# Every other key tile of the second attention's value product split into high and low parts

## What was changed

For key tiles 0, 2, 4 and 6 of each image ScalarE copies the probabilities into `p_hi` (rounded to the one-pass type), GpSimd subtracts to make `p_lo`, and VectorE makes `xs_hi` and `xs_lo`. TensorE multiplies high by high, high by low and low by high, each in one pass. These tiles have one buffer for each of the four parts, and one `xs` is left for the odd tiles. The exponential of an even tile waits for the low part of the even tile before instead of for that tile's value product. GpSimd's order is new, and the experts of an image are added one image earlier.

```diff
-    xs = [sb(f"xs{i}", [P, P]) for i in (0, 1)]
+    p_hi, p_lo = (sb(n, [P, SEQ], F32R) for n in ("p_hi", "p_lo"))
+    xs_hi, xs_lo = (sb(n, [P, P], F32R) for n in ("xs_hi", "xs_lo"))
+    xs = sb("xs", [P, P])
...
+        def low_probs(u, kt):
+
+            pool.wait_ge(S["p_hi"], TPB // 2 * u + kt // 2 + 1)
+            need(pool, S["av"], 8 * u + kt - 1)
+            pool.tensor_tensor(p_lo[:, :], prob[0][:, :], p_hi[:, :].bitcast(F32), ALU.subtract).then_inc(S["p_lo"], 1)
+
+        add_experts(1)
         for u in range(B):
-            if u + 1 < B:
-                add_experts(u + 1)
+            low_probs(u, 0)
+            low_probs(u, 2)
             if u + 1 < B:
                 normal_x(u + 1)
+            low_probs(u, 4)
             if u > 0:
                 normal_f(u - 1)
+            if u + 2 < B:
+                add_experts(u + 2)
+            low_probs(u, 6)
...
             if kt == 0:
                 need(pe, S["aT"], 2 * u)
-            pe.wait_ge(S["exp"], 8 * u + kt + 1)
             pe.wait_ge(S["xs"], 8 * u + kt + 1)
-            for hf in halves:
-                mm = pe.matmul(half(ps_a, hf), xs[kt % 2][:, :], half(prob[kt % 2], hf),
-                               start=(kt == 0), stop=(kt == TPB - 1))
+            if kt % 2 == 0:
+                pe.wait_ge(S["p_lo"], TPB // 2 * u + kt // 2 + 1)
+                for hf in halves:
+                    pe.matmul(half(ps_a, hf), xs_hi[:, :], half(p_hi, hf), start=(kt == 0), stop=False)
+                    pe.matmul(half(ps_a, hf), xs_hi[:, :], half(p_lo, hf), start=False, stop=False)
+                    mm = pe.matmul(half(ps_a, hf), xs_lo[:, :], half(p_hi, hf), start=False, stop=False)
+            else:
+                pe.wait_ge(S["exp"], 8 * u + kt + 1)
+                for hf in halves:
+                    mm = pe.matmul(half(ps_a, hf), xs[:, :], half(prob[1], hf), start=False, stop=(kt == TPB - 1))
             mm.then_inc(S["av"], 1)
...
         def exp(u, kt):
-            need(act, S["av"], 8 * u + kt - 1)
+            if kt % 2 == 0:
+                need(act, S["p_lo"], TPB // 2 * u + kt // 2)
+            else:
+                need(act, S["av"], 8 * u + kt - 1)
             act.wait_ge(S["top"], 8 * u + kt + 1)
             act.activation(prob[kt % 2][:, :], ps_s[kt % 2][:, :], ACT.Exp, bias=top_n[:, kt:kt + 1],
                            accum_out=sum_s[:, kt:kt + 1]).then_inc(S["exp"], 1)
+            if kt % 2 == 0:
+                act.wait_ge(S["exp"], 8 * u + kt + 1)
+                need(act, S["av"], 8 * u + kt - 1)
+                act.activation(p_hi[:, :], prob[0][:, :], ACT.Copy).then_inc(S["p_hi"], 1)
...
             need(dve, S["av"], 8 * u + kt - 1)
-            dve.tensor_scalar(xs[kt % 2][:, :], xn[u % 2][:, kt, :], inv_s[:, kt:kt + 1], None,
-                              ALU.mult).then_inc(S["xs"], 1)
+            if kt % 2 == 0:
+                dve.tensor_scalar(xs_hi[:, :], xn[u % 2][:, kt, :], inv_s[:, kt:kt + 1], None,
+                                  ALU.mult).then_inc(S["xs_hi"], 1)
+                dve.wait_ge(S["xs_hi"], TPB // 2 * u + kt // 2 + 1)
+                dve.scalar_tensor_tensor(xs_lo[:, :], xn[u % 2][:, kt, :], inv_s[:, kt:kt + 1],
+                                         xs_hi[:, :].bitcast(F32), ALU.mult, ALU.subtract).then_inc(S["xs"], 1)
+            else:
+                dve.tensor_scalar(xs[:, :], xn[u % 2][:, kt, :], inv_s[:, kt:kt + 1], None,
+                                  ALU.mult).then_inc(S["xs"], 1)
```

More of the change, by code:

```diff
@@ L1269, in phase3 @@
              "st rs nm xc xn x_ps x_hi x_lo k_ps k_hi k_lo "
-             "score top exp inv xs av aT o_ps h3 st_f rs_f nm_f xfc xf hT_ps hT_sb mean "
+             "score top exp p_hi p_lo inv xs_hi xs av aT o_ps h3 st_f rs_f nm_f xfc xf hT_ps hT_sb mean "
              "r_ps lg ex gate y_ps out").split()
```

## The program it belongs to

```python
def _L1_attn_ref(x, Wq, bq, Wk, bk, Wv, bv):
    q = jnp.einsum('bnd,ed->bne', x, Wq) + bq
    k = jnp.einsum('bnd,ed->bne', x, Wk) + bk
    v = jnp.einsum('bnd,ed->bne', x, Wv) + bv
    scale = jnp.sqrt(jnp.float32(q.shape[-1])) + 1e-06
    scores = jnp.einsum('bqd,bkd->bqk', q, k) / scale
    attn = jax.nn.softmax(scores, axis=1)
    out = jnp.einsum('bqk,bkd->bqd', attn, v)
    return out
...
h = h + _L1_attn_ref(_layernorm(h, axis=-1), ...)
h = h + _L1_ffn_ref(_layernorm(h, axis=-1), ...)   # one expert for each image, chosen from the mean of its tokens
```

## Where the time went without the edit

| | |
|---|---|
| time, median of 3 runs | 801.25 us (798.46 to 802.26) |
| the profiled execution | 798.8 us, its span 797.0 us, granted clock 0.965 |
| TensorE matmul, over the span | 684.4 us, 86% |
| VectorE | 499.2 us, 63% |
| ScalarE | 383.1 us, 48% |
| GpSimd | 332.9 us, 42% |
| 540 to 580 us alone | TensorE 38.04, VectorE 29.89, ScalarE 17.57, GpSimd 13.29 us of 40, granted clock 1.00 |
| value products (L1382), 256 records | 121.6 us busy |
| chain that ended last | TensorE 54%, VectorE 17%, issue 9%, GpSimd 9%, ScalarE 7% |

### Profiler output for the unedited kernel

The page is one execution under the profiler, slowest core; times in us unless marked ns, Lnnn a source line. Parts: engine busy times, 40 slices in busy tenths (PEclk is TensorE's granted clock), DMA queues, the critical chain, the costliest instruction groups (busy, mean ns, idle before and its releaser), DMA issues.

```text
span 797.0 us, 15143 instructions
## 1 busy us (share of the span) xinstructions
PE 684.4 (86%) x5080; PEld 503.2 (63%) x5080; DVE 499.2 (63%) x1458; ACT 383.1 (48%) x788; POOL 332.9 (42%) x357
## 2 busy tenths in 40 slices
PE   3889999899999988539999994899999999999983
PEld 1556666666666665339999992566656566665652
DVE  3357767766767767465565545658677585866643
ACT  2446666666666665423444432444443444444332
POOL 3143555555555553525666662325161423504020
PEclk9999999999999999759999997899999999999996
DMA  8200000000000000044422213100201010000001
GB/s 231 74 5 5 19 17 18 21 19 20 18 22 18 18 15 15 24 101 121 134 78 81 77 62 97 30 26 1 54 0 54 1 53 27 2 26 1 27 16 38
DMA packets 51027, 33.15 MB, mean 42 GB/s; under 512 B 14468, under 2 KB 47480, under 8 KB 50712
## 3 DMA queue, kind: packets, MB, share of 16 engines
q1 hardware_dynamic: 45372, 22.35, 10.4%
q0 software_dynamic: 4416, 9.09, 3.2%
q10 hardware_dynamic: 1164, 0.76, 0.4%
HBM read 18.90 MB, written 14.72 MB: 42 GB/s over the span
## 4 chain that ended last, share of the span: by engine, by line
PE 54%; DVE 17%; issue 9%; POOL 9%; ACT 7%; DMA 2%; ACTq 0%; POOLq 0%; DVEq 0%; SPq 0%
PE p_ps_a L1382 10%; PE ps_y L1084 8%; POOL p_sqe L367 2%; POOL p_xn L384 2%; DVE p_prob L782 2%; PE ps_h L1074 2%; PE ps_h L1075 2%; PE p_ps_r L484 2%; DVE p_top_n L1573 2%; PE ps_h L1076 2%; PE p_ps_s L1370 2%; PE p_ps_s L1372 2%; PE p_ps_s L1371 2%; ACT p_send L750 2%; PE p_ps_m L518 2%
## 5 line engine op out<-in xcount | busy, mean ns | idle before, releaser
L1502 ACT ACTIVATE p_prob<-p_ps_s,p_top_n 128x1024 f32<-128x1024 f32 x64 | 71.4, 1116 | 147.4 <-PE p_ps_a L1382 88.5
L1382 PE MATMUL p_ps_a<-p_prob,p_xs 128*128 128x512 f32 x256 | 121.6, 598 | 13.5 <-DVE p_xs L1581 13.4
L1573 DVE TENSOR_REDUCE p_top_n<-p_ps_s 128x1 f32<-128x1024 f32 x64 | 77.9, 1217 | 36.5 <-PE p_ps_s L1372 36.5
L1047 POOL DMA_INDIRECT yt_dram<-y_sb,to x74 | 72.2, 976 | 53.1 <-DVE y_sb L1177 37.2
L782 DVE TENSOR_TENSOR p_prob<-p_ps_s,p_causal 128x1024 f32<-128x1024 f32 x64 | 78.1, 1220 | 17.9 <-PE p_ps_s L473 17.9
L1382 PEld LDWEIGHTS p_ps_a<-p_prob,p_xs 128*128 128x128 f32 x256 | 45.0, 190 | 52.4 <-issue 44.1
L352 POOL DMA_INDIRECT xs_dram<-p_send,p_row_i x64 | 62.9, 983 | 32.3 <-issue 29.3
L1084 PE MATMUL ps_y<-w,hid 128*128 x592 | 71.8, 275 | 0.0
L1370 PE MATMUL p_ps_s<-p_x_hi,p_k_hi 128*128 128x512 f32 x128 | 67.4, 526 | 2.7 <-DVE p_k_lo L1587 1.5
L1084 PEld LDWEIGHTS ps_y<-w,hid 128*128 128x128 f32 x592 | 69.0, 192 | 0.0
L1328 POOL TENSOR_TENSOR p_xn<-h,p_rs 128x512 f32<-128x512 f32 x14 | 14.3, 1040 | 127.3 <-DVE p_nm L1594 127.3
(11 more groups left out here) (235 smaller groups left out, 1628.8 us busy)
## 6 DMA issues: line engine op xcount, KB each, us to landing
xe<-xs_dram SPq DMA_DIRECT2D x37, 129.0 KB, 2.2
out<-p_o_sb SPq DMA_DIRECT2D x16, 256.0 KB, 2.4
back<-yt_dram SPq DMA_DIRECT2D x7, 512.0 KB, 4.3
w<-in_L_ffn_w SPq DMA_DIRECT2D x12, 256.0 KB, 5.1
yt_dram<-y_sb,to POOLq DMA_INDIRECT x74
xs_dram<-p_send,p_row_i POOLq DMA_INDIRECT x64, 2.4
we<-in_L_ffn_We SPq DMA_DIRECT2D x4, 256.0 KB
be<-in_L_ffn_be SPq DMA_DIRECT2D x1, 1024.0 KB
```

Source lines behind the costliest of these rows:

```text
L1047: pool.indirect_dma_start(out=m.yt_dram, in_=y_sb[(j - 1) % NY][:, s, :], in_offset=None, out_offset=bass.IndirectOffsetOnAxis(ap=to[(j - ...
L1382: mm = pe.matmul(half(ps_a, hf), xs[kt % 2][:, :], half(prob[kt % 2], hf), start=(kt == 0), stop=(kt == TPB - 1))
L1502: act.activation(prob[kt % 2][:, :], ps_s[kt % 2][:, :], ACT.Exp, bias=top_n[:, kt:kt + 1], accum_out=sum_s[:, kt:kt + 1]).then_inc(S["exp ...
L1573: dve.tensor_reduce(top_n[:, kt:kt + 1], ps_s[kt % 2][:, :], AXX, ALU.max, negate=True).then_inc(S["top"], 1)
```

## Forecast, written ahead of the run

TensorE, busy 38.0 of 40 us, was taken to bound most of the second attention. Net 0.3 us an image, 2.4 us over eight, plus 1.5 us for VectorE slowed by GpSimd, gave 805 us, range 794 to 817.

## On the chip

The kernel now needs 7.5% more time.

The changed kernel takes 861.16 us (858.88 to 863.86), the one before 800.8 us on the same chip: 1.0751 times as long, 95% interval 1.0705 to 1.0797. The prediction was 805 us, range 794 to 817.

A forecast was written before the change was run, and what follows sets the result against it.

The forecast's parts named there:

- the gain of 32 split tiles: TensorE, second attention: each split tile takes 0.34 us off, 11 us at most; most was expected not to arrive.
- GpSimd's subtraction: Low probabilities on GpSimd: a full-tile subtraction, sized by its full-tile addition of 2.41 us.
- ScalarE's extra copy: ScalarE's high copy, about 1.05 us, fits where ScalarE no longer waits for the previous product.
- VectorE's run before tile 2: Two added operations, about 0.33 us each, lengthen it by 0.65 us; tile 0's gain is lost; +0.3 us net.
- the path through the router's mean: The longer VectorE chain through the router's mean gives +0.6 us, the same as tile 6's late subtraction.
- VectorE's slowing: VectorE slowed by GpSimd working beside it: an estimate of 1.5 us, added to 2.4 us over eight images.
- The sum: The forecast's total: 0.3 us an image, 2.4 us over eight, and 1.5 us for VectorE slowed by GpSimd.
- the subtraction of tile 4: On GpSimd ahead of the normalisation that the transposes read: about +0.65 us there, less 0.34 us for tile 4.
- that of tile 6: GpSimd's subtraction waits for normalisation and both expert additions, to about 597.9: +0.6 us; tile 6 then gives 0.34 us back.
- three slips of 0.3 us: Net delays in each image at tile 2, tile 4 and tile 6, summed as 0.3 us an image.

## Looking back

### Why the prediction was wrong

**Main cause.** GpSimd's full-tile subtraction of the probabilities holds VectorE's operations up until it ends, VectorE is late for TensorE, and TensorE's clock falls with the waits. With the subtraction cut to one column the kernel took 816.0 us in the place of 861.2. The second cause is VectorE's second scaling of the rows, held in turn by GpSimd's normalisation, which the kernel had before: with that scaling left out too it took 794.0 us, 22 us less. With GpSimd as long busy but only writing, in three pieces, it took 828.5 us, and with the subtraction whole but in four pieces, 2.80 us in the place of 2.37 for a tile, 845.7 us. A longer chain was faster, so at least these 15 us are the length of one operation, and not that of the chain.

**The accounts.** TensorE's waits in the body of the stage (510 to 770 us before, 510 to 835 us after) rose from 15.5 to 53.8 us: +38. The granted clock there fell from 1.00 to 0.89, some 72 us at the low level: up to +36. The products themselves, at full clock: -11. That is about +63, beside 64.5 us between the two spans. The clock's term is an upper bound, since some 7 of the 72 us passed in waits, so the closeness is a check of the order and no proof.

**What was right.** The prediction put the one-pass product at 0.23 us and the gain of 32 split tiles at 11 us, at the full clock: starts 0.23 us apart were measured, and with the subtraction at one column and the second scaling left out the kernel gained 8 us. It put GpSimd's subtraction at 2.41 us (2.37 measured). It said that ScalarE's extra copy fits, and TensorE waited for a probability tile once, for 1.0 us. It named the right places, VectorE's run before tile 2 and the path through the router's mean.

**The first step that failed: VectorE's slowing, sized at 1.5 us over the stage.** The sum took the second scaling at 0.33 us and let GpSimd's work count as a small surcharge. It read one held operation (a scaling of 0.51 us) as how bad it gets. The same image of the kernel before has two that are held longer, for which TensorE did not wait:

```profile
587.47 0.91 DVE L1581 TENSOR_SCALAR p_xs<-p_xn,p_inv_s 128x128 f32<-128x128 f32 x1
...
590.24 1.90 POOL L1318 TENSOR_TENSOR back<-back,gate 128x1024 f32<-128x1024 f32 x1
...
591.51 0.72 DVE L1581 TENSOR_SCALAR p_xs<-p_xn,p_inv_s 128x128 f32<-128x128 f32 x1
```

The last, 0.29 us where GpSimd is idle, ends at 592.23, just behind GpSimd's multiplication (592.14). The sum and the combination met no GpSimd operation in that kernel, so for them it showed 0.16 us alone. Some VectorE operations, then, are held until the GpSimd operation beside them ends, and the change put a 2.4 us operation into the stage 32 times. Six of seven combinations of mean and variance and seven of eight sums met it, and all thirteen ended within 0.03 us after it. The combination of mean and variance went from 0.16 to 1.49 us on average, the sum of two numbers for the router from 0.16 to 1.37 us, the second scaling took 0.76 us where 0.35 is its undisturbed time: 9.3, 9.7 and 13 us in all (10.4 - 1.1, 11.0 - 1.3 and 32 x 0.41). The first two are the subtraction's; of the 13 us at most 2 are, since with one column the second scaling still took 0.71 us. The first two, and the second scaling of tile 2, lie on VectorE's runs that TensorE waits for: the wait before tile 2 rose from 0.8 to 3.4 us, where the forecast had put 0.65 us more on VectorE's run, and fell to 1.8 us with the subtraction at one column; one of 1.5 us is new before the router's product. Rewriting the small operations did not mend it: with these reading one tensor each the kernel took 853 to 868 us in four runs, and the scaling behind the sum was held 1.48 us in the sum's place.

By the Trainium skill, page "SBUF — State Buffer", section "SBUF: two separate sides", VectorE and GpSimd share a pair of ports under an exclusive lock, held for the whole instruction, and a VectorE operation with two SBUF inputs contends only with a GpSimd operation that reads SBUF. This case agrees: beside the subtraction, which reads, the sum of two tensors took up to 1.67 us, and beside GpSimd writes of 0.95 us it stayed at 0.16 us. A scaling with one tensor, which is not of that form, was held by the writes too, from 0.29 to 0.92 us on average.

**The second step that failed: the clock was left out.** The sum took every product at the full level, 2.4 GHz, because the clock was 1.00 through the stage before. There TensorE's longest regular waits were 0.8 and 1.16 us. After the change it idled 3.4 us ahead of tile 2 and about 1.5 us twice around the router, and the records show the low level, 1.2 GHz, in every image; one-pass products then start 0.43 us apart. Kept busy with 192 products that add zero (44 us of work), TensorE held 0.99 and the kernel took 848.7 us, 12.5 us less. With the three products put back to one ordinary product the waits were the same, the clock was 0.96 in the place of 0.89, and the one run took 853.1 us, 8 us less. With the subtraction at one column the same step raised the clock from 0.97 to 0.99 and left the time as it was (818.4 against 816.0 us). So the split's nominal gain of 11 us was not there in either case; that it turned into a loss rests on one run, and why the split lowers the clock is not shown. By the Trainium skill, page "TensorE: Matmul & The Clock Gate", section "Part 1: The HAM clock gate (the "warmup" mystery)", the clock is gated to half by how busy the array has been; the two levels (starts 0.23 and 0.43 us apart) and the fall to the low one in images with waits of 3.4 us agree with this trace.

**The steps that did not matter.** The prediction let the subtraction of tile 4 delay the next transposes by 0.65 us in each image and that of tile 6 end last before its product. TensorE waited for the normalisation in one place of the body (3.3 us) and for a low part once (2.0 us). The forecast took three slips of 0.3 us in an image as one and the same; had it added them, it would have had 0.9 us an image, 7 us in all, still far from 60.

**What stays open.** How the loss divides between waits and clock is known only within bounds, since each makes the other: the clock costs 36 us at most, and 12.5 us at least if the added products did nothing but hold it up. Reading and the length of a single GpSimd operation were not varied one by one: the run that only wrote changed both. Of the 45 us that went with the subtraction, four pieces gave back 15; how the other 30 divide is not shown.

### What to carry to other kernels

Before work is moved to GpSimd, look at what VectorE does meanwhile: the price is not GpSimd's own time but up to the whole length of one GpSimd operation for each VectorE operation of a held form that meets it, however small, if VectorE is the last before TensorE. Look in the trace of the kernel before for an operation whose time differs from one place to the next, and take the longest of them, not the first. What meets no GpSimd operation there can still be held later, as the sum and the combination of this kernel were. Where it must be there, short pieces cost less than one long operation (845.7 against 861.2 us here). A gain in TensorE's own work is worth its nominal size only where its waits stay as they are; where they grow, count the products after them at the low clock too (0.43 us in the place of 0.23 here).

### What the hardware showed that was not expected

- An addition of one number a partition on VectorE took 1.64 us beside a GpSimd operation that read two tensors.
- The reciprocals (0.15 us), the batch statistics (0.28 us) and the maxima out of PSUM (1.22 us) kept their average times to 1% with the same GpSimd work in the stage, and scalings of a single column with a scalar from memory took 0.20 us beside the subtraction.
- At the low level three one-pass products took 3 x 0.43 = 1.29 us for a half of 512 columns, longer than one ordinary float32 product at the full level (1.72 / 2 = 0.86 us). At the same level the split still wins: the ordinary product's two records start 0.85 us apart at the low level in the run with ordinary products (two such distances), thus an estimate of 1.7 us for a half.
